# Attention scores by heads on row tiles, with another division of the work among the engines

## The diff under test

Scores are computed for each head with fp32 matmuls of 32 rows, four heads on four row tiles, each head into a PSUM bank of its own that holds the four batches of a group. The split of queries and keys, the block-diagonal tiles and their DMAs go; VectorE copies queries and keys as fp32. Probabilities are turned by head, two banks are copied at once. GpSimd adds `x1` and does the second normalisation for all groups but the last; `x1` is written where it is kept. The hidden states of four groups are turned, three groups normalised and the first group projected during the last recurrence body; the attention loop is unrolled.

```diff
 # TensorE
-        HG_BANK, Q_BANK, K_BANK, O_BANK = 0, 1, 2, 3
-        S_BANK, PT_BANK = (4, 5), (6, 7)
+        TOKEN_BANK, VALUE_BANK, PT_BANK, S_BANK = 0, 1, (2, 3), (4, 5, 6, 7)
...
+            def masks(g, h):
...
+                    pe.wait_ge(exp_done, (g - 1) * HEADS + h + 1)
+                pe.matmul(bank[:, S_BANK[h], :].rearrange("i (b j) -> i b j", b=GB), ident_bf[:],
+                          mask[:].to_broadcast([P, GB, P]), start=True, stop=False)
-            def scores(g, q, b):
...
-                pe.matmul(out_bank, ident_bf[:], mask[:].to_broadcast([P, HEADS, P]), start=True, stop=False)
-                tokens = slice(b * P, (b + 1) * P)
-                product(out_bank, q_hi[q][:, tokens], q_lo[q][:, tokens], k_diag[q][:, b, :, :], k_diag[q][:, GB + b, :, :],
-                        False, True).then_inc(s_mm, 1)
+            def scores(g, q):
...
+                pe.wait_ge(k_done, g + 1)
+                pe.wait_ge(q_done, g + 1)
+                for b in range(GB):
+                    for h in range(HEADS):
+                        mm = pe.matmul(bank[:, S_BANK[h], batch(b)], queries[q][head(h), batch(b)], keys[q][head(h), batch(b)],
+                                       start=False, stop=b == GB - 1)
+                mm.then_inc(s_mm, 1)
...
+            def piece_v(g, q):
+                pe.wait_ge(k_done, g + 1)
+                reach(pe, scaled_done, g - 1)
...
+            def values(g, q):
+                pe.wait_ge(pT_done, 2 * g + 2)
+                pe.wait_ge(v_done, g + 1)
+                pe.wait_ge(k_done, min(g + 3, GROUPS))
...
             def body(g, q):
-                scores(g, q, 0)
...
-                piece_o(g - 1, r)
+                piece_k(g + 1, r)
+                piece_q(g + 1, r)
+                masks(g + 1, 0)
+                values(g - 1, r)
+                turn_probs(g, 0)
+                turn_probs(g, 1)
+                masks(g + 1, 1)
+                turn_x1(g + 2, q)
+                turn_outputs(g - 1, r)
+                masks(g + 1, 2)
+                piece_v(g + 1, r)
+                masks(g + 1, 3)
+                scores(g + 1, r)
+                turn_probs(g, 2)
+                turn_probs(g, 3)
+                turn_states(g + 4, q)
 # ScalarE
-            def high_k(g, q):
...
-            def high_q(g, q):
...
+            def copy_pT(g, pair):
+                act.wait_ge(pT_mm, g * HEADS + 2 * pair + 2)
+                reach(act, pv_mm, g)
+                act.copy(probsT[:, 2 * pair:2 * pair + 2, :], bank[:, PT_BANK[0]:PT_BANK[1] + 1, :]).then_inc(pT_done, 1)
             def body(g, q):
                 exponentials(g, q, 0)
+                copy_pT(g - 1, 1)
                 exponentials(g, q, 1)
+                copy_oT(g - 1, r)
                 exponentials(g, q, 2)
                 exponentials(g, q, 3)
+                copy_pT(g, 0)
+                copy_x1T(g + 2, q)
+                copy_v(g + 1, r)
 # VectorE
             def body(g, q):
+                residual1(g + 3, r)
                 maximum(g, 1)
+                copy_k(g + 1, r)
+                copy_q(g + 1, r)
                 maximum(g, 2)
                 maximum(g, 3)
+                stats_1(g + 3, r)
+                mean_var_1(g + 3, r)
+                scale(g - 1, r)
+                stats_2(g - 2, q)
+                mean_var_2(g - 2, q)
+                norm1(g + 3, r)
+                reciprocal(g, q)
+                maximum(g + 1, 0)
+                last_norm2(g - 2, q)
 # GpSimd
+            def add_x1(g, q):
...
+                pool.tensor_tensor(z[q][:], z[q][:], x1_of(g), ALU.add).then_inc(z_done, 1)
+            def norm2(g, q):
...
+                for b in range(GB):
+                    last = pool.tensor_scalar(res[q][:, b, :], z[q][:, b, :], mv2[q][:, b, 0:1], rstd2[q][:, b:b + 1],
+                                              ALU.subtract, ALU.mult)
             def body(g, q):
+                gather_state(g + 5, r)
+                rstd_1(g + 3, r)
+                rstd_2(g - 2, q)
+                add_x1(g - 1, r)
+                norm2(g - 2, q)
```

More of the change, by code:

```diff
@@ L165, in build @@
         y = [sb(ctx, f"y{q}", [P, GB, DIM]) for q in range(2)]
-        x1 = [sb(ctx, f"x1{q}", [P, GB, DIM]) for q in range(2)]
+        x1_first = sb(ctx, "x1_first", [P, FIRST * GB, DIM])
         x1T = [sb(ctx, f"x1T{q}", [P, GB * STEPS]) for q in range(2)]
[L169 to L172, removed]
+        queries = [sb(ctx, f"queries{q}", [P, GB * STEPS]) for q in range(2)]
+        keys = [sb(ctx, f"keys{q}", [P, GB * STEPS]) for q in range(2)]
+        v = [sb(ctx, f"v{q}", [P, GB, DIM]) for q in range(2)]
+        probs = [sb(ctx, f"probs{h}", [P, GB, STEPS]) for h in range(HEADS)]
+        oT = [sb(ctx, f"oT{q}", [P, GB * STEPS]) for q in range(2)]
         stats1 = [sb(ctx, f"stats1{q}", [P, GB, 6]) for q in range(2)]
@@ L233, in build @@
         ctx.enter_context(attn_mem)
[L234 to L241, removed]
+        x1_rest = sb(attn_mem, "x1_rest", [P, BATCH - FIRST * GB, DIM])
+        probsT = sb(attn_mem, "probsT", [P, HEADS, GB * STEPS])
         z = [sb(attn_mem, f"z{q}", [P, GB, DIM]) for q in range(2)]
         res = [sb(attn_mem, f"res{q}", [P, GB, DIM]) for q in range(2)]
-        neg_max = [sb(attn_mem, f"neg_max{q}", [P, HEADS]) for q in range(2)]
+        neg_max = sb(attn_mem, "neg_max", [P, HEADS, GB])
         den = [sb(attn_mem, f"den{q}", [P, GB * HEADS]) for q in range(2)]
@@ L275, in build @@
             sem(s) for s in ("cell_done", "tanh_done", "hid_done", "hid_hi_done", "hid_split", "last_hi_done", "last_split"))
[L277 to L283, removed]
+        hg_done, hgT_mm, y_done, bn1_done, mv1_done, rstd1_done, x1_done = (
+            sem(s) for s in ("hg_done", "hgT_mm", "y_done", "bn1_done", "mv1_done", "rstd1_done", "x1_done"))
+        x1T_mm, x1T_done, q_mm, q_done, k_mm, k_done, v_mm, v_done = (
+            sem(s) for s in ("x1T_mm", "x1T_done", "q_mm", "q_done", "k_mm", "k_done", "v_mm", "v_done"))
         oT_done, o_mm, rden_done, scaled_done, z_done, bn2_done, mv2_done, rstd2_done, res_done = (
@@ L311, in window, with x1_of, head, batch @@
             return part.rearrange("k (w s) b -> k w s b", s=p)[:, :, j.step, :]
-        HG_BANK, Q_BANK, K_BANK, O_BANK = 0, 1, 2, 3
-        FIRST_HG_BANK = 4 + GATE_F
-        S_BANK, PT_BANK = (4, 5), (6, 7)
+        TOKEN_BANK, VALUE_BANK, PT_BANK, S_BANK = 0, 1, (2, 3), (4, 5, 6, 7)
+        HGT_BANK = {0: TOKEN_BANK, 1: PT_BANK[0], 2: PT_BANK[1]}
+        X1T_BANK = {0: TOKEN_BANK, 1: PT_BANK[0]}
+        def x1_of(g):
+            return x1_first[:, g * GB:(g + 1) * GB, :] if g < FIRST else x1_rest[:, (g - FIRST) * GB:(g - FIRST + 1) * GB, :]
+        def head(h):
+            return slice(h * HEAD_DIM, (h + 1) * HEAD_DIM)
+        def batch(b):
+            return slice(b * P, (b + 1) * P)
         AX_BANK, XW_BANK, AH_BANK, HW_BANK, GATE1_BANK, W_BANK = 0, 1, 2, 3, (4, 5, 6), (7, 4, 5, 6)
@@ L347, in lstm_schedule, with attention_schedule @@
                         between(n)
-        def attention_schedule(engine, body, first):
-            for g in range(first, 4):
+        def attention_schedule(body):
+            for g in range(GROUPS + 2):
                 body(g, g % 2)
[L355 to L363, removed]
         def exists(g):
@@ L390, in _, with load_again, store @@
                     load_x(i * 2 + (2 + q), q)
[L392 to L417, removed]
+            def load_again(g):
+                if not exists(g):
+                    return
+                if g < 2:
+                    sp.wait_ge(ax_mm, GROUPS)
+                reach(sp, y_done, g - 1)
+                sp.dma_start(xr[g % 2][:], x_groups[g]).then_inc(x_in[g % 2], 16)
+            def store(g, q):
+                if not exists(g):
+                    return
+                sp.wait_ge(res_done, g + 1)
+                sp.dma_start(out_groups[g], res[q][:]).then_inc(stored[q], 16)
+            for g in range(FIRST + 1):
+                load_again(g)
             def body(g, q):
[L420 to L424, removed]
+                load_again(g + FIRST + 1)
+                store(g - 2, q)
+            attention_schedule(body)
             for q in range(2):
@@ L490, in rstd, with rstd_2 @@
                 pool.tensor_tensor(rstd[q][:], var[q][:], minus_half[:], ALU.pow).then_inc(rstd_done, 1)
[L492 to L496, removed]
             def rstd_1(g, q):
                 rstd(g, q, mv1, mv1_done, var1, var1_done, rstd1, rstd1_done)
+            def rstd_2(g, q):
+                rstd(g, q, mv2, mv2_done, var2, var2_done, rstd2, rstd2_done)
+            def add_x1(g, q):
+                if not exists(g) or g == GROUPS - 1:
+                    return
+                pool.wait_ge(scaled_done, g + 1)
+                pool.wait_ge(x1_done, g + 1)
+                pool.tensor_tensor(z[q][:], z[q][:], x1_of(g), ALU.add).then_inc(z_done, 1)
+            def norm2(g, q):
```

(144 more changed lines are left out.)

203 lines of the change are left out of this document (68 added, 135 removed).

## The computation

```python
h = relu(einsum('ts,bsh->bth', adj, x @ Wg0 + bg0))
h = relu(einsum('ts,bsh->bth', adj, h @ Wg1 + bg1))
for p in range(1, 5):                       # windows of p steps
    nw = 128 // p
    last = lstm_last(Wih[p-1], Whh[p-1], bih[p-1], bhh[p-1], h[:, :nw*p].reshape(64*nw, p, 128))
    h = h.at[:, arange(nw)*p + p - 1].set(last.reshape(64, nw, 128))
x1 = layernorm(x + h)
q, k, v = split_heads(x1 @ W)               # 4 heads of 32
scores = einsum('bhid,bhjd->bhij', q, k) / sqrt(32) + where(adj == 0, -inf, 0)
out = layernorm(x1 + einsum('bhij,bhjd->bhid', softmax(scores), v))
```

## The kernel as it stood

| what | before |
|---|---|
| median of three runs | 534.66 us (531.61 to 534.85) |
| the profiled execution, its own time and its span | 532.17 us, 530.4 us |
| PE, DVE, ACT, POOL busy, share of the span | 93%, 77%, 73%, 34% |
| 0 to 330 us | graph stage and recurrence |
| 333 us to the end | attention |
| one head's four exponentials with the readings of their sums (L937 x8 in the chain of waits) | 1.41 us |
| adding `x1` to the scaled outputs (L1166), one group | 0.69 us |
| second normalisation (L1176), one of four in a group | 335 ns |
| copy of turned probabilities from PSUM (L947), 128x512 | 599 ns |
| key DMAs (k_diag<-k_parts) | 64, 128 KB each, 2.8 us to landing |

### Profiler output for the unedited kernel

How to read it: one execution, slowest core, us unless ns; L and a number is a source line. 1 busy time by engine, 2 the same in 40 slices (tenths; PEclk the granted TensorE clock), 3 DMA queues, 4 the chain that set the end, 5 groups by cost and what they waited for, 6 DMA issues and landing times.

```text
span 530.4 us, 9548 instructions
## 1 busy us (share of the span) xinstructions
PE 494.6 (93%) x2948; PEld 386.2 (73%) x2948; DVE 407.2 (77%) x849; ACT 389.0 (73%) x1030; POOL 178.9 (34%) x198
## 2 busy tenths in 40 slices
PE   5899999899999999999998699799999999999992
PEld 4798988677778999988886577466666666666661
DVE  2668787977777877776556855679999999999965
ACT  2588888877777666767566355888888888888992
POOL 3014334444355333425112522223333333333311
PEclk9999999999999999999999899999999999999997
DMA  7311110100000000000000002223334433433222
GB/s 200 100 37 43 43 55 20 41 0 1 0 2 0 2 0 1 1 1 0 1 1 0 1 13 48 59 61 80 80 83 93 101 81 94 103 79 79 62 61 59
DMA packets 45788, 23.71 MB, mean 45 GB/s; under 512 B 1952, under 2 KB 45248, under 8 KB 45760
## 3 DMA queue, kind: packets, MB, share of 16 engines
q1 hardware_dynamic: 45408, 23.21, 17.8%
q10 hardware_dynamic: 352, 0.15, 0.1%
HBM read 10.76 MB, written 4.19 MB: 28 GB/s over the span
## 4 chain that ended last, share of the span: by engine, by line
PE 71%; DVE 10%; ACT 7%; issue 6%; POOL 3%; DMA 1%; DVEq 0%; POOLq 0%; SPq 0%; ACTq 0%
PE bank L540 16%; PE bank L541 16%; PE bank L542 16%; DVE x L1132 3%; PE bank L745 3%; PE bank L571 3%; PE bank L733 2%; PE bank L690 2%; PE bank L696 2%; PE bank L561 2%; ACT probs L937 2%; POOL rstd L490 2%; PE bank L551 2%; PE bank L759 2%; PE bank L680 2%
## 5 line engine op out<-in xcount | busy, mean ns | idle before, releaser
L888 ACT ACTIVATE gate<-bank,gate_bias 128x512 f32<-128x512 f32 (+1 forms) x182 | 113.4, 666 | 24.6 <-PE bank L542 23.5
L937 ACT ACTIVATE probs<-bank,neg_max 128x128 f32<-128x128 f32 x256 | 92.0, 393 | 0.8 <-DVE neg_max L1093 0.8
L540 PE MATMUL bank<-state_hi,wih_lo 128*128 128x512 f32 (+1 forms) x182 | 72.1, 396 | 0.0
L542 PE MATMUL bank<-state_hi,wih_hi 128*128 128x512 f32 (+1 forms) x182 | 71.4, 392 | 0.0
L541 PE MATMUL bank<-state_lo,wih_hi 128*128 128x512 f32 (+1 forms) x182 | 71.3, 392 | 0.0
L891 ACT ACTIVATE cell_tanh<-cell 128x512 f32<-128x512 f32 (+1 forms) x50 | 30.6, 613 | 54.0 <-DVE cell L1074 47.8
L467 POOL TENSOR_TENSOR cell<-gate,cell 128x512 f32<-128x512 f32 (+1 forms) x32 | 42.4, 1325 | 82.2 <-ACT gate L888 82.1
L937 ACT ACTIVATION_READ_ACCUMULATOR probs<-bank,neg_max 128x1 f32 x256 | 59.3, 232 | 0.0
L488 POOL TENSOR_TENSOR var<-mv,eps 128x4 f32<-128x4 f32 x32 | 6.5, 202 | 132.9 <-DVE mv L1106 132.9
L1093 DVE TENSOR_REDUCE neg_max<-bank 128x4 f32<-128x512 f32 x64 | 43.6, 682 | 7.7 <-PE bank L542 5.7
L947 ACT COPY probsT<-bank 128x512 f32<-128x512 f32 x64 | 38.3, 599 | 15.1 <-PE bank L745 14.2
(11 more groups left out here) (119 smaller groups left out, 1195.0 us busy)
## 6 DMA issues: line engine op xcount, KB each, us to landing
xr<-in_x SPq DMA_DIRECT2D x32, 256.0 KB, 2.9
k_diag<-k_parts SPq DMA_DIRECT2D x64, 128.0 KB, 2.8
out_dram<-res SPq DMA_DIRECT2D x16, 256.0 KB, 2.4
state<-in_L_gnn_Whh SPq DMA_DIRECT2D x1, 768.0 KB, 10.7
wqkv<-in_L_gnn_W SPq DMA_DIRECT2D x1, 192.0 KB, 6.9
wg<-in_L_gnn_Wg ACTq DMA_DIRECT2D x2, 64.0 KB, 2.7
bg_rows<-in_L_gnn_bg SPq DMA_DIRECT2D x2, 64.0 KB, 4.9
adj_nat<-in_adj SPq DMA_DIRECT2D x1, 64.0 KB, 2.1
```

The lines of the kernel that those rows point to most:

```text
L540: pe.matmul(out_bank, lo, x_hi, start=first, stop=False)
L542: return pe.matmul(out_bank, hi, x_hi, start=False, stop=last)
L888: act.activation(columns(gate[j.turn][k], p), columns(bank[:, j.banks + k, :], p), GATE_FUNCTION[k], bias=gate_bias[:, 4 * (p - 1) + k:4 * ...
L937: e = act.activation(probs[b % 2][:, h, :], bank[:, S_BANK[b % 2], h * P:(h + 1) * P], ACT.Exp, bias=neg_max[b % 2][:, h:h + 1], accum_out ...
```

## A guess before measuring

The prediction took a loop through scores, maxima, exponentials and copies to bound each attention group at about 10.9 us, 1.1 less over fifteen groups. It summed 535 - 16 + 1 to 520 us, range 508 to 536.

## On the chip

Run time went down by 4.2%.

The change takes 511.25 us (median of four runs, 510.33 to 512.17) where the kernel before takes 534.61 us: a ratio of 0.958, 95% interval 0.954 to 0.961, 23 us faster.

A forecast was written before the change was run, and what follows sets the result against it.

The forecast's parts named there:

- Row tiles overlap as the column tiles of the value matmuls do, 1.4 us for sixteen: Attention scores on TensorE: with masks 1.0 + 1.4 = 2.4 us a group, 1.3 us less than 3.7.
- the sum: Whole kernel: 535 - 16 + 1, from the attention groups' gain and the extra preparation; 520 us predicted.
- A group takes 10.9 us, by a loop through the maxima and exponentials: Attention groups: about 10.9 us each, 1.1 less over fifteen groups, 16 us saved.
- The forecast loop: Attention group: last mask and scores 1.7 us, maximum 0.7, exponentials 5.6, copies 1.4, handovers 1.4; 10.8 us.
- the 1.4 us for handovers: Attention group's loop: some 1.4 us of handovers and in-order waiting within its 10.8 us.
- VectorE falls from 11.2 to 9.5 us a group: Attention group: VectorE loses the x1 add (0.69 us) and second normalisation (1.1 us), to about 9.5 us.
- The forecast's warning that GpSimd might slow VectorE: Attention stage: GpSimd slowing VectorE while both work would give back part of the gain; no size given.
- The last group needs about 20 us after its scores, which fits: End of the kernel: the pipeline is shallower there, but the last group needs about 20 us after its scores.
- The preparation inside the recurrence costs 1 to 2 us: Recurrence before the attention: the extra preparation there costs 1 to 2 us.
- row tiles one after another, 555 us: Attention scores: 1.06 us per four, 5.2 us a group on the loop, kernel about 555 us; chance of slower 0.17.
- Its group of 13.4 us: Attention group under the rival: about 13.4 us, with scores costing 5.2 us on the loop.
- where 1 was allowed: The + 1 in the forecast's 535 - 16 + 1, for extra preparation inside the recurrence, put at 1 to 2 us.

The follow-up runs named there:

- a run that stayed at full clock there: The changed kernel with the two loops around the score matmuls exchanged, so four successive matmuls stay on one row tile and bank; 536.25 us (one execution).

## Looking back

### Why the prediction was right

The main cause of the 23 us is that TensorE needs less time for a group of the attention, 10.05 us instead of 11.98: the scores of four heads run on four row tiles at once. Two engines lay close together as bounds, though, and each half of the change was needed for the other:

| | VectorE adds and normalises | GpSimd adds and normalises |
|---|---|---|
| old scores, or 32-row scores four in a row on a tile | 533 us (kernel before) | 536.25 us (four in a row on a tile) |
| four row tiles at once | 522.0 us | 511.25 us (the change) |

The kernel before lacks the rest of the change as well (the longer lookahead, turning and weighing by head); the other three have it.

With the score matmuls of the change put in an order that keeps four in a row on one tile, the kernel took 536.25 us (one execution), no faster than before: sixteen matmuls took 2.75 us instead of 1.11, a group 11.69 us instead of 10.05. With add and second normalisation put back on VectorE it took 522.0 us: a group rose to 11.26 us with VectorE busy in 52.3 of 54 us. Two trials of giving GpSimd that work in the kernel before took 563.73 and 559.81 us, since in its old order the input load, and then the gathering of states, waited behind GpSimd's slow normalisation, 3.2 us a group. The nearest to relief alone in a better order is the 536.25 us: there scores and masks cost TensorE 3.6 us a group, about the 3.7 of the kernel before, and a group is only 0.3 us shorter.

Point by point:

- Forecast 520 us, range 508 to 536, faster; measured 511.25. Right in direction, and the measured time lies in the range.
- "Row tiles overlap as the column tiles of the value matmuls do, 1.4 us for sixteen": the mechanism was right, and they took 1.11. By their order alone they are 2.75 / 1.11 = 2.5 times as fast, and that order still lets one head overlap the next. Four on one tile take 0.99 us by their records; sixteen without any overlap would be 4 x 0.99 = 3.96 us, an estimate, 3.6 times the 1.11. The Trainium skill, "TensorEngine Tiling (Array Packing)", section "Theoretical Speedup", gives up to four times for a dimension of 32 or less. The trace agrees: once started, four records begin every 0.11 us, where one tile alone begins one. Besides, the sixteen value matmuls, issued together, fell from 1.44 to 1.01 us, which the sum didn't have.
- "A group takes 10.9 us, by a loop through the maxima and exponentials": this step was mis-sized and named the wrong chain. A group measured 10.05 us, and the chain of waits over it is TensorE's own program with 0.70 us of VectorE's scaling in it. The forecast loop is there, but it takes about 9.6 us: from the start of the scores to the end of the last exponential are 9.24 us, and the mask behind that, 0.31 us to the next scores, waited 0.5 us more for TensorE's value projection. The term that was mis-sized is the 1.4 us for handovers: scores and mask (1.4 us), the first maximum (0.7) and exponentials with copies (7.3) leave about 0.2. Fifteen groups gave about 30 us, where 16 were forecast.
- "VectorE falls from 11.2 to 9.5 us a group": it fell to 8.6 (46.18 us in 54, a group of 10.05). The rest is the first normalisation, four pieces in 1.08 us instead of 2.17; before, the pieces that ran beside a GpSimd copy took 607 to 1134 ns and the others 335, and in the change no copy runs beside it. The forecast's warning that GpSimd might slow VectorE came out the other way round.
- "The last group needs about 20 us after its scores, which fits": this failed. From the start of the last scores to the end were 29.4 us, where the kernel before took 22.3 from the first scores of its last group. GpSimd's 3.13 us normalisation ahead of the last root, the order of VectorE's last statistics, and TensorE's matmuls at 1.2 GHz made 6.6 us of it: with all three mended it was 22.8 us, nearer the 20 that were forecast, and the kernel took 505.48. By the two traces the order is 4.4 us of that and the clock 2.2. Moving the normalisation alone gave 28.1 us.
- "The preparation inside the recurrence costs 1 to 2 us": the first mask came 1.3 us later, and the first scores 3.2. Most of the difference is the four masks ahead of the scores, 1.85 us at 1.2 GHz (0.50 granted) after a wait of 2.45 us for the copy of the keys; in a run that stayed at full clock there they took 0.96. This was read from the two traces and not tried.
- The rival, "row tiles one after another, 555 us": the order that comes nearest to it took 536.25, because the heads still overlap in part, sixteen in 2.75 us and not the 4.2 that the rival counts. Four on one tile do take as long as four ordinary ones, 0.99 us by the records, so the rival's price for no overlap was about right. Its group of 13.4 us is 0.2 short of its own terms (10.8 - 1.7 + 4.5 = 13.6).

The gain in the groups was under-forecast by 14 us, and the two ends gave back 10 us where 1 was allowed; the errors partly cancelled. That the total came within 9 us of the forecast is to that extent luck.

### What to carry to other kernels

When two engines are each busy for over nine tenths of a period, cost both halves of a change together: here, with the rest of the change in place, overlap alone brought 11 us and relief alone nothing, and both 23. Before an in-order engine gets slow work, see what else waits in its queue, in the steady state (the next gather, the next load) and at the end (the last root); a normalisation that is off the path in the middle is on it in the last group. Price the end by its own chain: here it grew from 22.3 to 29.4 us, and 6.6 us of that could be mended.

### What the runs showed of the hardware that was not expected

- Four fp32 matmuls of 32 x 128 on four row tiles cost 0.28 us (sixteen in 1.11), and four on one tile 0.99 us, like four of 128 x 128 (0.97). Issued four to a tile, each tile's four begin 0.55 us after the last tile's, while those still run, and sixteen take 2.75 us.
- VectorE's 128x128 tensor_scalar takes 335 ns alone, and 607 to 1134 ns where a GpSimd copy of 128x512 runs beside it (601 in the mean of the first normalisation, of which half the pieces met a copy). In the run with the second normalisation on VectorE it was 464 ns in the mean, again with half the pieces beside the copy (591 ns against 338), and 336 ns for the first normalisation, which ran apart from it. GpSimd's reciprocal root shows no such effect in the changed kernel: the first normalisation takes 334 ns beside it. GpSimd's own tensor_scalar (800 ns each) shows little: where it ran beside VectorE's first normalisation, in the trial of GpSimd's normalisation in the kernel before, the pieces took 334 to 407 ns.
- After a wait of 2.23 us for a copy and 1.5 us of work, TensorE's granted clock fell from 1.00 to 0.50 (1.2 GHz) at about 487 us and stayed there for the last 23 us. With 8 and 12 mask matmuls in the two waits of 2.2 us, and 4 and 2 in later ones, it stayed at 1.00 until TensorE's last matmuls. A wait of 2.45 us at the start of the attention was followed by 0.50 too, from 330.6 to 332.5 us; in two runs where that wait was 1.75 and 1.79 us the clock stayed at 1.00.
